# Context loaded turned as well, and the second chunk pair of feed-forward weights quantised behind the head

**Trace summary.** How to read it: one execution, slowest core, us unless ns; L and a number is a source line. 1 busy time by engine, 2 the same in 40 slices (tenths; PEclk the granted TensorE clock), 3 DMA queues, 4 the chain that set the end, 5 groups by cost and what they waited for, 6 DMA issues and landing times.

```text
span 256.2 us, 4340 instructions; the slowest of 8 cores (251.2 to 256.2 us)
## 1 busy us (share of the span) xinstructions
PE 193.0 (75%) x1670; PEld 124.8 (49%) x1670; DVE 194.9 (76%) x325; ACT 166.5 (65%) x373; POOL 25.2 (10%) x40
## 2 busy tenths in 40 slices
PE   0398999884777977987797949739967868719954
PEld 0276897321543534834573528527835546503422
DVE  1329734979708999899669990999795999787993
ACT  2322465673599999799979870962699968701431
POOL 0200003013000010000001010100000000001770
PEclk9999888865578886888888885775899999956999
DMA  6999995978981398522732662170599401400002
GB/s 164 278 316 326 328 326 112 150 127 166 241 147 22 63 216 171 87 43 54 219 79 43 124 117 52 25 139 3 107 194 190 76 3 32 82 3 0 0 0 82
DMA packets 26579, 31.41 MB, mean 123 GB/s; under 512 B 18488, under 2 KB 18872, under 8 KB 26560
## 3 DMA queue, kind: packets, MB, share of 16 engines
q1 hardware_dynamic: 23680, 20.66, 31.0%
q0 software_dynamic: 2880, 10.49, 24.3%
HBM read 36.78 MB, written 0.52 MB: 146 GB/s over the span
## 4 chain that ended last, share of the span: by engine, by line
PE 32%; DVE 31%; ACT 21%; issue 8%; DMA 4%; POOL 1%; SPq 1%; POOLq 1%; DVEq 0%; ACTq 0%
ACT ps L1079 9%; PE ps L492 5%; PE ps L514 5%; DMA region<-wq_t 4%; PE ps L566 4%; PE ps L407 4%; PE ps L426 3%; PE ps L528 3%; ACT region L1094 3%; DVE region L828 3%; DVE region L870 3%; PE ps L599 2%; DVE FI L705 2%; ACT ps L1143 2%; ACT FT L1012 2%
## 5 line engine op out<-in xcount | busy, mean ns | idle before, releaser
L492 PE MATMUL ps<-lnT,WR 128*128 128x256 f16 x384 | 65.5, 319 | 12.0 <-ACT ps L1079 4.9
L1079 ACT ACTIVATE ps<-ps,RQ 128x256 f32<-128x256 f32 x144 | 56.5, 575 | 15.3 <-PE ps L492 15.1
L492 PEld LDWEIGHTS ps<-lnT,WR 128*128 128x128 f16 x384 | 37.1, 110 | 39.3 <-ACT ps L1079 19.3
L566 PE MATMUL ps<-region,WR 128*128 128x256 f16 x256 | 34.2, 280 | 9.9 <-DVE ps L909 4.1
L1143 ACT ACTIVATE ps<-ps,RO 128x256 f32<-128x256 f32 x90 | 35.0, 571 | 7.4 <-PE ps L566 7.1
L566 PEld LDWEIGHTS ps<-region,WR 128*128 128x128 f16 x256 | 23.4, 99 | 20.1 <-issue 15.3
L1193 POOL DMA_DIRECT2D WR<-pieces x20 | 11.2, 563 | 126.2 <-PE ps L492 94.3
L1012 ACT ACTIVATE FT<-FA 128x1408 bf16<-128x1408 bf16 x12 | 17.9, 1494 | 4.3 <-DMA FA<-ff 4.3
L828 DVE TENSOR_TENSOR region<-region,CT 128x512 f32<-128x512 f32 x32 | 19.9, 684 | 0.0
L1094 ACT ACTIVATE region<-ps,SQ 128x256 f32<-128x256 f32 x48 | 19.8, 668 | 0.0
L665 DVE TENSOR_SCALAR FM<-FT 128x2816 uint16<-128x2816 uint16 x6 | 5.3, 889 | 18.4 <-ACT FT L1012 18.4
(11 more groups left out here) (112 smaller groups left out, 298.0 us busy)
## 6 DMA issues: line engine op xcount, KB each, us to landing
WR<-pieces POOLq DMA_DIRECT2D x20, 512.0 KB, 7.3
FA<-ff SPq DMA_DIRECT2D x12, 704.0 KB, 11.4
region<-ctx SPq DMA_DIRECT2D x8, 512.0 KB, 15.7
region<-wq_t SPq DMA_DIRECT2D x1, 1024.0 KB, 10.8
region<-wk SPq DMA_DIRECT2D x1, 1024.0 KB, 13.7
X<-x SPq DMA_DIRECT2D x1, 512.0 KB, 4.4
out<-region SPq DMA_DIRECT2D x2, 256.0 KB, 2.1
region<-FM SPq DMA_TRANSPOSE x12, 4.0
```

Source lines behind the costliest of these rows:

```text
L492: mm = pe.matmul(ps[:, b, m * TOK:(m + 1) * TOK], w, lnT[:, z, g], start=(g == 0 and m == 0 and z == 0), stop=(z == 1), skip_group_check=True)
L566: mm = pe.matmul(ps[:, bank, n % 2 * TOK:(n % 2 + 1) * TOK], w, CX[:, z, h], start=(h < 2 and n % 2 == 0 and z == 0), stop=(z == 1), skip_ ...
L1079: ins = act.activation(at, at, ACT.Identity, scale=RQ[:, g, 2 * u + m:2 * u + m + 1])
```

**Starting point.**

- median of 3 runs: 257.24 us (256.54 to 257.45)
- profiled execution: 257.95 us, span 256.2 us (core 1)
- cores, spans: 251.2 to 256.2 us
- TensorE, weight load: 193.0 us (75%), 124.8 us (49%)
- VectorE, ScalarE, GpSimd: 194.9 us (76%), 166.5 us (65%), 25.2 us (10%)
- DMA: 31.41 MB, mean 123 GB/s

**Task.**

```python
def cross(text, features):                     # text = layernorm(x), features = ctx (64, 257, 512)
    Q = text @ Wq.T + bq;  K = features @ Wk.T + bk
    attn = softmax(Q @ K.T / sqrt(512));       return attn @ features
def dequant_matmul(x, qw, scales):             # groups of 128 rows share a scale
    return x @ ((qw - 8) * repeat(scales, 128, axis=0))
def attention(h):                              # 32 query heads, 8 key/value heads of 128, rotary, causal
    q, k, v = (dequant_matmul(h, qw, s) for qw, s in (q_w, k_w, v_w))
    return dequant_matmul(softmax(rope(q) @ rope(k).T / sqrt(128), causal) @ v, qw_o, scales_o)
def mx_linear(x, w):                           # shared exponent per 32: floor(log2(amax)) - 2
    return mx_quant(x, 3) @ mx_quant(w, 1).T
def ffn(x):                                    # 512 -> 1376 -> 512
    return mx_linear(silu(mx_linear(x, w_gate)) * mx_linear(x, w_up), w_down)
x = x + cross(layernorm(x), ctx);  x = x + attention(layernorm(x));  x = x + ffn(layernorm(x))
```

**Patch.** The host also hands over the context turned (features on partitions, all 257 keys), and the kernel loads it into THT beside the context itself; the 64 transposes, their copies and `put_last` go. The two cross weights move into the memory of slots 4 to 7, so pieces 4 to 7 come only after them. The loads of SyncE's queue change order (Wq ahead of chunk 0, turned context ahead of the context, chunks 2 and 3 behind piece 1), and GpSimd's pieces wait for `ctx_in[5]`; pieces 6 and 7 are loaded in group 0. Zero points 0 to 3 go from ScalarE to VectorE. Of the second chunk pair the size passes go behind `x1_high`, `ff_floor` and `ff_rounded` into group 0, `ff_capped` and `ff_last` into group 1; the later pairs shift too, and ScalarE takes the rescaling of 19 heads instead of 15.

```diff
@@ -165,17 +165,17 @@
         a = Space(region, 0, REGION)
-        ths = a.at
-        WqT, Wk = a.take([KC, D]), a.take([KC, D])
-        a.at = ths + QB * KC * (KEYS + 1)
-        THT = [a.take([QB, KC, KEYS + 1]), Space(region, ths, a.at).take([QB, KC, KEYS + 1])]
+        WqT, Wk = (WR[:, k:k + 2].rearrange("p s c -> p (s c)").bitcast(F32).rearrange("p (k d) -> p k d", k=KC)
+                   for k in (SLOTS - 4, SLOTS - 2))
+        THT = a.take([B, KC, KEYS])
         xnT = a.take([KC, TOK])
         qt_at = a.at
         QT = a.take([KC, TOK])
         SS = Space(region, qt_at, a.at).take([NT, KEYS + 1])
         QP = xnT
         CN = a.take([B, KH, D])
-        CL, LT = a.take([D]), a.take([KC, B])
+        CL = a.take([D])
         PR = a.take([NT, KEYS + 1])
         PTX = a.take([NT, (KH + 1) * P])
@@ -300,23 +297,23 @@
         SCORES_HEAD = {4: 3}
         CONTEXT_HEAD = {3: (2, 0), 6: (2, 1), 11: (3, 0), 17: (3, 1)}
         SOFTMAX_1_HEAD, EXP_HEAD, SOFTMAX_2_HEAD = {5: 3}, {0: 2, 7: 3}, {1: 2, 8: 3}
-        POINT_GROUP = {0: (5,), 1: (6,), 2: (7, 8), 3: (9,), 4: (10,), 5: (11,), 6: (12, 13), 7: (14,)}
-        LOAD_GROUP = {1: (8,), 2: (9, 10), 3: (11,), 4: (12,), 5: (13,), 6: (14, 15), 7: (16, 17)}
+        POINT_GROUP = {1: (5, 6), 2: (7, 8), 3: (9,), 4: (10,), 5: (11,), 6: (12, 13), 7: (14,)}
+        LOAD_GROUP = {0: (6, 7), 1: (8,), 2: (9, 10), 3: (11,), 4: (12,), 5: (13,), 6: (14, 15), 7: (16, 17)}
         POINT_HEAD = {2: 15, 7: 16, 14: 17, 18: 18, 23: 19}
-        FF_SIZE_GROUP = {0: (4, 5), 2: (6, 7), 4: (8,), 5: (9,)}
-        FF_SCALE_GROUP, FF_FLOOR_GROUP, FF_ROUND_GROUP = {0: 2, 2: 3, 6: 4}, {1: 2, 3: 3}, {1: 2, 4: 3}
-        FF_CAP_GROUP, FF_LAST_GROUP = {0: 1, 2: 2, 5: 3}, {0: 1, 2: 2, 5: 3}
-        FF_SIZE_HEAD = {7: 10, 9: 11}
-        FF_FLOOR_HEAD, FF_ROUND_HEAD, FF_CAP_HEAD, FF_LAST_HEAD = {0: 4, 16: 5}, {1: 4, 19: 5}, {4: 4, 22: 5}, {9: 4, 24: 5}
-        FF_SCALE_HEAD = {13: 5}
-        SCALAR_HEADS = (0, 1, 4, 5, 6, 8, 9, 11, 13, 14, 16, 19, 20, 22, 24)
+        FF_SIZE_GROUP = {0: (4, 5), 2: (6, 7), 5: (8,), 6: (9,)}
+        FF_SCALE_GROUP, FF_FLOOR_GROUP, FF_ROUND_GROUP = {1: 2, 4: 3}, {0: 1, 2: 2, 5: 3}, {0: 1, 2: 2, 6: 3}
+        FF_CAP_GROUP, FF_LAST_GROUP = {1: 1, 3: 2, 7: 3}, {1: 1, 3: 2}
+        FF_SIZE_HEAD = {8: 10, 11: 11}
+        FF_SCALE_HEAD, FF_FLOOR_HEAD, FF_ROUND_HEAD = {3: 4, 16: 5}, {7: 4, 19: 5}, {9: 4, 21: 5}
+        FF_CAP_HEAD, FF_LAST_HEAD = {12: 4, 24: 5}, {0: 3, 14: 4, 26: 5}
+        SCALAR_HEADS = (0, 1, 3, 4, 5, 6, 7, 8, 9, 11, 12, 14, 16, 17, 19, 21, 22, 24, 26)
         def by_blocks(ap):
             return ap.rearrange("p (b e) -> p b e", e=MX)
@@ -356,26 +353,26 @@
             def load_ctx(b):
                 sp.dma_start(CN[:, b], ctx[b, 0:KH * P, :].rearrange("(h p) d -> p h d", p=P)).then_inc(ctx_in[b], 16)
+            def load_keys(b):
+                sp.dma_start(THT[:, b], ctx_t[b]).then_inc(keys_in[b // QB], 16)
             sp.dma_start(X[:], x.rearrange("(t p) d -> p t d", p=P)).then_inc(x_in, 16)
             sp.dma_start(CT[:], consts).then_inc(consts_in, 16)
+            sp.dma_start(WqT, wq_t.rearrange("(k p) d -> p k d", p=P)).then_inc(wq_in, 16)
             load_ff(0)
-            sp.dma_start(WqT, wq_t.rearrange("(k p) d -> p k d", p=P)).then_inc(wq_in, 16)
             sp.dma_start(bqS, bq).then_inc(bias_in, 16)
             sp.dma_start(bkS, bk).then_inc(bias_in, 16)
-            sp.dma_start(LT, last_keys_t).then_inc(last_in, 16)
-            sp.dma_start(CL[0:B], ctx[:, KH * P, :]).then_inc(last_in, 16)
+            sp.dma_start(Wk, wk.rearrange("(k p) d -> p k d", p=P)).then_inc(wk_in, 16)
             load_ff(1)
-            sp.dma_start(Wk, wk.rearrange("(k p) d -> p k d", p=P)).then_inc(wk_in, 16)
-            for b in range(2):
-                load_ctx(b)
-            load_ff(2)
-            for b in range(2, QB):
-                load_ctx(b)
-            load_ff(3)
-            for b in range(QB, B):
-                load_ctx(b)
+            for b in range(B):
+                load_keys(b)
             sp.dma_start(SQ[:], s_qkv).then_inc(scales_in, 16)
             sp.dma_start(SO[:], s_o).then_inc(scales_in, 16)
+            sp.dma_start(CL[0:B], ctx[:, KH * P, :]).then_inc(last_in, 16)
+            for b in range(B):
+                load_ctx(b)
+            sp.wait_ge(piece_in[1], 16)
+            load_ff(2)
+            load_ff(3)
             for c in range(FF_SLOTS, NFF):
                 load_ff(c)
             sp.wait_ge(s_done, NT * PAIRS)
@@ -407,17 +404,6 @@
                     mm = pe.matmul(ps[:, m // 2, m % 2 * TOK:(m % 2 + 1) * TOK], WqT[:, k, m * P:(m + 1) * P], xnT[:, k],
                                    start=(k == 0), stop=(k == KC - 1))
                 mm.then_inc(qt_done, 1)
-            def turn_ctx(b):
-                pe.wait_ge(ctx_in[b], 16)
-                if b == 3:
-                    pe.wait_ge(qp_ready, KC)
-                wait(pe, tht_ready, b - 1)
-                for k in range(KC):
-                    for h in range(KH):
-                        at = k % 2 * KH * P + h * P
-                        mm = pe.transpose(ps[:, turn_bank(b) + k // 2, at:at + P], CN[:, b, h, k * P:(k + 1) * P], ident)
-                mm.then_inc(tr_done, 1)
             pe.wait_ge(wk_in, 16)
             pe.wait_ge(bias_in, 32)
             pe.wait_ge(qt_ready, KC)
@@ -426,8 +412,6 @@
                     mm = pe.matmul(ps[:, 2 + m // 2, m % 2 * TOK:(m % 2 + 1) * TOK], Wk[:, k, m * P:(m + 1) * P], QT[:, k],
                                    start=(k == 0), stop=(k == KC - 1))
                 mm.then_inc(qp_done, 1)
-                if m % 2 == 1:
-                    turn_ctx(m // 2)
             for T in range(NT):
                 for k in range(KC):
                     mm = pe.matmul(ps[:, QB_BANK, 400 + T:401 + T], QT[:, k, T * P:(T + 1) * P], bkS[:, k:k + 1],
@@ -435,13 +419,12 @@
             mm.then_inc(qb_done, 1)
             def scores_x(T):
-                pe.wait_ge(tht_ready, QB * T + QB)
-                pe.wait_ge(last_put, T + 1)
+                pe.wait_ge(keys_in[T], 16 * QB)
                 pe.wait_ge(qp_ready, KC)
                 for k in range(KC):
                     for j in range(QB):
                         mm = pe.matmul(ps[S * j:S * (j + 1), SX_BANK[T], 0:KEYS], QP[:, k, T * P + S * j:T * P + S * (j + 1)],
-                                       THT[T][:, j, k, 0:KEYS], start=(k == 0), stop=(k == KC - 1))
+                                       THT[:, QB * T + j, k], start=(k == 0), stop=(k == KC - 1))
                 mm.then_inc(sx_done, 1)
             def turn_p(T):
@@ -454,7 +437,9 @@
             def attend(T):
                 pe.wait_ge(pt_ready, T + 1)
                 pe.wait_ge(qb_ready, 1)
-                pe.wait_ge(last_in, 32)
+                pe.wait_ge(last_in, 16)
+                for j in range(QB):
+                    pe.wait_ge(ctx_in[QB * T + j], 16)
                 pe.matmul(ps[:, AV_BANK[T]], PTX[0:B, T, KH * P:KH * P + P], CL[0:B], start=True, stop=False, skip_group_check=True)
                 for h in range(KH):
                     for j in range(QB):
@@ -465,12 +450,9 @@
             def turn_x1(T):
                 pe.wait_ge(x1n_ready, T + 1)
                 turn_tokens(T, 4 + T, XN, l2_tr)
-            for b in range(2, B):
-                turn_ctx(b)
-                if b == QB:
-                    scores_x(0)
+            scores_x(0)
+            scores_x(1)
             turn_p(0)
-            scores_x(1)
             attend(0)
             turn_p(1)
             attend(1)
@@ -726,13 +708,6 @@
             ln_apply(1, 1, xn_ready)
             v.wait_ge(consts_in, 16)
             v.tensor_copy(identb, ident).then_inc(identb_ready, 1)
-            def put_last(T):
-                if T == 0:
-                    v.wait_ge(last_in, 32)
-                else:
-                    v.wait_ge(qp_done, KC)
-                v.tensor_copy(THT[T][:, :, :, KH * P].rearrange("p j k -> p k j"), LT[:, :, T * QB:(T + 1) * QB]).then_inc(last_put, 1)
             def softmax_x(T):
                 v.wait_ge(qb_ready, 1)
                 v.wait_ge(sx_done, T + 1)
@@ -781,28 +756,28 @@
                 v.nop(nofuse=True).then_inc(ratios_ready, 1)
             ff_scales(0)
-            put_last(0)
             ff_floor(0)
             ff_rounded(0)
             ff_capped(0)
             ff_last(0)
-            put_last(1)
-            ff_scales(1)
+            ratios()
             v.wait_ge(qb_done, 1)
             v.tensor_copy(qb, ps[:, QB_BANK, 400:400 + NT]).then_inc(qb_ready, 1)
             softmax_x(0)
             finish_x(0)
-            ratios()
             softmax_x(1)
             finish_x(1)
-            ff_floor(1)
             residual_x(0)
             ln_apply(2, 0, x1n_ready)
-            ff_rounded(1)
+            zero_point(0)
             residual_x(1)
+            zero_point(1)
             x1_low(0)
```

(50 more changed lines are left out.)

**Estimate beforehand.** A serial head was taken to bound the kernel up to the first projection, ScalarE and VectorE behind it; -9.5 + 1.5 + 3.5 = -4.5 us gave 252.7, stated as 252 us, range 246.5 to 257.5.

**Outcome.** New time over old: 1.0206, so slower.

The changed kernel takes 262.21 us in the median (261.16 to 264.36, 4 runs), against 257.35 us of the kernel before in the same runs: ratio 1.0206, 95% interval 1.0136 to 1.0275. The forecast was 252 us. Medians are over all executions, ratios leave out those in which one die or the whole chip ran slower than it mostly does, whatever the kernel.

The account below looks back on a forecast made before the run.

Parts of the forecast that it names:

- -9.5 us for the head: Serial stretch up to the first projection: it would start at about 57 us instead of 66.36, 9.5 us earlier.
- +1.5 for the size passes: Two size passes ahead of ScalarE's first scaling would wait 1 to 2 us for chunks requested at about 48 us.
- +3.5 for the moved work: Second chunk pair's work, some 10 us, lands on VectorE behind the head; 3 to 4 us lost there.
- the 4.2 MB: Additional context loaded in the head: 13 us at 328 GB/s, expected hardly to hold attention.
- The first pieces at about 47 us: Weight pieces in the head: the first would be there at about 47 us, after all context at 43 us.
- The other side, 259 us: Slower case: VectorE starts groups 8 us behind, rotary products hold ScalarE's outputs, late pieces hold projections; 259 us, chance 0.13.

**Why the prediction was wrong.**

The main cause: the feed-forward chunks land late, and ScalarE, which takes its work in the written order, stands in front of them ahead of the scalings that the projections need. The change adds 4.2 MB of context to DMA engines that were already full, and asks for these chunks only behind the context and the first two weight pieces (chunks 2 and 3 at 53.7 us on core 7; at 14.8 and 27.6 us on the slowest core before). From the first projection to GpSimd's load in group 1 the changed kernel took 20.2 us instead of 14.3 (means of the cores). These 5.9 us are more than the head's gain of 5.3 us, and ScalarE's wait for chunks, which was nothing before, is 5.4 of them. Over all cores of all kernels that were traced, this stretch without that wait is 13.9 to 15.3 us (16.1 and 16.4 on two of 64 cores), though TensorE's granted clock in it went from 0.58 to 0.88. VectorE waited for weight pieces too, 10.3 us on core 7, but that did not set the time: with pieces 2 and 3 loaded directly behind 0 and 1 it waited 0 us in this stretch, ScalarE waited 4.9 to 13.9 us for chunks, and the kernel took 268.5 us. With seven of the eight untransposed context blocks left out as well (3.7 MB), and the pieces started when the remaining one was there, ScalarE's wait was 0 on all cores and the same program took 255.7 us. With four blocks left out and nothing else but the pieces' gate changed, the ratio to the kernel before fell from 1.021 to 1.003. No run moved the chunks ahead of the context, so what the bytes cost and what their order costs stays open.

Of the forecast's sum, -9.5 us for the head, +1.5 for the size passes and +3.5 for the moved work, the stages show -5.3, +5.9 and +2.6 us in the mean of the cores.

**That the size passes ahead of the first scaling wait 1 to 2 us: the step that failed.** It was sized at 1.5 us and cost 5.9. The forecast priced the 4.2 MB rightly, at 13 us of DMA time (327 GB/s were measured), and asked only whether attention would wait for them, which it hardly did. It did not ask what stood behind them. Up to the first projection the kernel before moved 15.2 MB and the changed one 15.3 MB (rate times length of the stretches), but 4.2 MB of these are the turned context: some 4 MB more of pieces and chunks were still to come when group 0 began, and the DMA share stayed at 1.0 until about 98 us. The saving on the engines was real; it was paid in the resource that the page before already showed full, 328 GB/s at a share of 1.00 from 22 to 38 us. On core 7 chunks 2 to 5 were asked for at 53.7 us, not at 48. ScalarE's first scaling came 3.8 us behind the first projection, 1.1 us before the change, and two more size passes waited for their chunks behind it.

**The first pieces at about 47 us: mis-sized.** The second one landed at 53.7 us. A piece was counted by the 0.5 MB that it writes. Its queue holds 23.6% of 262.6 us for 20 pieces, so one takes 3.1 us of all DMA engines, twice what 0.5 MB take at 327 GB/s: the weights lie in memory as 32-bit integers and are cast on the way (40.97 MB were read from the memory where 35.60 MB were moved). For two pieces that is 3 us more than counted, of the 6.7 us that were missing. When their gate opened at 42.9 us two context blocks were still to come, about 3 us more at 327 GB/s (an estimate). Chunks 2 to 5 and pieces 2 and 3 are held back until then, so this error moved everything after it.

**The head 9.5 us shorter: right in kind, too much in size.** On the slowest core the first projection started 4.2 us earlier, in the mean of the cores 5.3 us. Chunk 1 landed only at 19.7 us, so VectorE finished the first chunk pair at 34.2 us; the 5 us of scale ratios then stood ahead of the softmax until 39.1 us. And the 16 matmuls of the first attention took 3.64 us, where they took 2.31 us before. With the ratios moved behind the softmax the first residual came up to 5 us earlier, and the kernel took 261.2 us: a shorter head alone gave back at most 1 us.

**3 to 4 us lost to moved work on VectorE: right in kind, 2.6 us.** Behind the load in group 1 the changed kernel lost 0.2 us up to the first output product and 2.4 us between the first and the last one. In that last stretch VectorE was busy 53.5 us instead of 49.4 (medians of the cores), so it stood only some 4 us there. That is the later pairs' work, less four head scalings; the loss is there in every variant (57.6 to 58.0 us in the mean, 55.2 before), with one context block as well. Leaving out 9 us of the second pair's work in groups 0 and 1 made the kernel only some 1.6 us faster (ratio 1.014 against 1.021, with intervals that overlap). No run put the later pairs back, so that they are the cause of the 2.4 us is read from the busy times alone.

**The other side, 259 us.** The forecast had named late pieces and a late VectorE, whose rotary products hold ScalarE, as the strongest way to slower, at a chance of 0.13. Late transfers were right. But the ones that counted were the chunks, and they held ScalarE directly: with two zero points moved behind ready work VectorE waited 6.7 instead of 11.2 us for pieces (medians), and the stretch stayed at 20.2 us.

**Between the cores.** The slowest core lay 4.2 us above the median core in the four executions of the changed kernel (3.2 to 5.7) and 1.8 and 2.4 us in the two sets of the kernel before. The time is that of the slowest core, so this is about 2 of the 4.9 us. ScalarE's wait for chunks differs between the cores, from 2.4 us on the one with the shortest span (252.3 us) to 8.6 us (260.2 us), but the slowest core had 4.9 us, so this is a part at most. The rest was not tested.

The Trainium skill, "DMA: Bandwidth & Descriptors", section "SWDGE vs HWDGE vs iDMA", says that software-made and hardware-made descriptors feed different queues in each DMA engine, which takes turns between them. The trace is in line with it, though full engines alone would do the same: piece 4, issued at 58.81 us behind four chunk loads of the other queue that were issued from 53.72 us, took 18.83 us to land, where the median of the pieces is 7.9.

**What to carry to other kernels.**

Work saved on an engine and paid in bytes is free only while the DMA engines have room. Where their share is 1.0, sum the bytes up to the first use of everything queued behind the new load, not only up to the use of the load itself, and count a casting load by what it reads. When a queue in written order mixes work that is ready with work that waits for a transfer, look first at which of these waits stands ahead of the flow that feeds all engines: here the waits of four size passes of 1.4 us among the first scalings cost 5.4 us, more than 9 us of VectorE's work did. To find the wait that counts, subtract each candidate from the length of the stretch, core by core, and see which one leaves a constant.

**What the runs showed of the hardware.**

- Filling the DMA's hole made it worse. In the changed kernel the share fell to 0.30 from 50 to 56 us. With pieces 2 and 3 issued into this hole it was 1.05, and the kernel was 1.9% slower, as the chunks came later.
- TensorE ran at half its clock through the attention. The granted clock is 0.50 from 50 to 62 us, 1.2 of 2.4 GHz, after TensorE had stood for 4.5 us ahead of 41.65 us. In the kernel before, transposes and copies kept it busy for 10.97 of the 12 us from 38 to 50, and the first attention took 2.31 us instead of 3.64; its second, at 55.75 us, took 3.64 us too. The Trainium skill, "TensorE: Matmul & The Clock Gate", Part 1, says that the throttled state is the default and that activity releases it. These stretches agree, and so do the first matmuls (next point).
- A granted clock of 1.00 at the very start is not to be trusted. The windows give 1.00 for the first 13 us, but the matmuls of L392 (128x128 f32) took 421 ns at 7 to 9 us, as they did at a granted 0.50 at 56 and 60 us. Those of L404 (128x256 f32) took 631 ns up to about 13 us and 388 ns behind it. By the durations TensorE began at the lower level.
